# Plain-score bias in 64-row bf16 tiles, three of four gates by Silu, and cross values from 16-bit key and weight parts, in a decoder block on eight cores

### What is the reference?

```python
x = x + self_attn(layernorm(x), Wq, Wk, Wv, Wo)                  # causal, 16 heads
# cross attention, pos = a 128x128 bias per batch element
qp = (layernorm(x) @ Wq.T + bq) * 16 ** -0.5
kp = ctx @ Wk.T + bk
vp = kp @ Wv.T + bv                                              # values come from the projected keys
w = softmax(mask + einsum('bhid,bhjd->bhij', qh, kh) + pos[:, None])
x = x + (w @ vh) @ Wo.T + bo
# FFN: activations rounded to 8-bit steps, weights to -1, 0, 1 times a scale; inner size 1024
gate = silu(bitlinear(layernorm(x), w_gate)); up = bitlinear(layernorm(x), w_up)
x = x + bitlinear(gate * up, w_down)
```

### What does the change do?

Four things. (1) The bias of the cross attention's plain scores is kept in bf16 and added by four matmuls of 64 rows each instead of two of 128 rows in 32-bit; a copy of it with its two halves of rows swapped is made by two DMAs. (2) The weights of the cross values are split into a 16-bit lead (ScalarE) and rest (GpSimd), and the values are projected in three 16-bit products instead of one 32-bit product. (3) For batch elements 1, 2 and 3 the gate is one Silu on ScalarE, written straight to the gate tile; a dummy Silu is called ahead of them; the scales lose the half. Element 0 keeps tanh and the product on VectorE. (4) The order of calls on all four engines, and USES, are changed throughout. The core of the diff:

```diff
+SILU = (1, 2, 3)
-        pos_n, pos_hi, pos_lo = (sb(n, [P, B, T], F32R) for n in ("pos_n", "pos_hi", "pos_lo"))
+        pos_hi, pos_lo = (sb(n, [P, B, T], F32R) for n in ("pos_hi", "pos_lo"))
+        pos_n, pos_sw = (sb(n, [P, B, T], BF16) for n in ("pos_n", "pos_sw"))
...
+            sp.wait_ge(posn_ready, 1)
+            for i in range(2):
+                sp.dma_start(pos_sw[i * R:(i + 1) * R, :, :], pos_n[(1 - i) * R:(2 - i) * R, :, :]).then_inc(possw_in, 16)
...
             def cross_values(j):
                 if j == 0:
-                    pe.wait_ge(k2_full, KT)
-                    pe.wait_ge(w_in["wv2"], 16)
+                    pe.wait_ge(k2_lo, KT)
+                    pe.wait_ge(wv2_lo, 1)
...
                     for kk in range(KT):
-                        last = nc.tensor.matmul(columns("v2", j)[:, i * D:(i + 1) * D], k_full[:, kk, tok], w["wv2"][:, kk, :],
-                                                start=(kk == 0), stop=(kk == KT - 1))
+                        for ks, ws in ((0, 0), (0, 1), (1, 0)):
+                            last = nc.tensor.matmul(columns("v2", j)[:, i * D:(i + 1) * D], part["k2"][:, ks, kk, tok], wv2_parts[:, ws, kk, :],
+                                                    start=(n == 0), stop=(n == 3 * KT - 1))
+                            n += 1
...
                     for half in range(H2):
-                        nc.tensor.matmul(out[half], ident_r[:, :], over_heads(pos_n[:, u % B, :]), start=True, stop=False,
-                                         skip_group_check=True)
+                        for i in range(2):
+                            rows = slice(i * R, (i + 1) * R)
+                            bias, one = (pos_n, IDENT) if i == half else (pos_sw, IDENT_SW)
+                            nc.tensor.matmul(out[i], bf[rows, one:one + P], over_heads(bias[rows, u % B, :]), start=(half == 0),
+                                             stop=False, skip_group_check=True)
...
+            def load_silu():
+                act.wait_ge(const_set, 2)
+                nc.scalar.activation(warm[:, :], ones[:, 0:1], ACT.Silu)
+
+            def gate_silu(b, j):
+                if j == 0:
+                    act.wait_ge(gs_ready, 2 * b + 1)
+                act.wait_ge(gate_ps, 2 * b + j + 1)
+                if b > 0:
+                    products_ready(act, b - 1, j)
+                nc.scalar.activation(gate[j][:, :], columns("gate", b, j), ACT.Silu, scale=gate_scale[:, b:b + 1]).then_inc(silu_done, 1)
...
+                if b in SILU:
+                    nc.vector.tensor_scalar(gate_scale[:, one], amax[:, one], silu_col[:, :], None, ALU.mult).then_inc(gs_ready, 1)
+                    nc.vector.tensor_scalar(prod_scale[:, one], amax[:, one], up_col[:, :], None, ALU.mult).then_inc(gs_ready, 1)
+                    return
```

TensorE's list now begins (the rest is reordered in the same way):

```diff
             turn_rows(0)
+            keys(0)
             queries(0)
-            keys(0)
+            picks("k1", 0)
             turn_rows(1)
             picks("q1", 0)
-            picks("k1", 0)
-            keys(1)
             queries(1)
-            turn_rows(2)
             plain_scores(0, 0)
             plain_scores(0, 1)
...
```

More of the change, by code:

```diff
@@ L95 @@
 USES = (
[8 rows of a table removed]
-    ("turned", 3, 1), ("q2", 1), ("nmT", 4), ("wo", 2), ("wsum", 1), ("pv", 3, 0), ("pick", "q2", 1), ("turned", 4, 0),
[10 rows of a table removed]
+    ("rows", 0), ("k", 0), ("q", 0), ("pick", "k1", 0), ("rows", 1), ("pick", "q1", 0), ("q", 1), ("plain", 0, 0),
+    ("plain", 0, 1), ("k", 1), ("v", 0), ("nmT", 0), ("k2", 0), ("pick", "k1", 1), ("rows", 2), ("turned", 0, 0),
+    ("pick", "q1", 1), ("k2", 1), ("plain", 1, 0), ("rows", 3), ("pv", 0, 0), ("turned", 0, 1), ("plain", 1, 1), ("q", 2),
[4 rows of a table added]
+    ("nmT", 3), ("wo", 1), ("pick", "q2", 0), ("wsum", 1), ("turned", 3, 0), ("plain", 4, 0), ("pv", 2, 1), ("qT", 1),
+    ("turned", 3, 1), ("plain", 4, 1), ("q2", 1), ("yT", 2), ("pv", 3, 0), ("nmT", 4), ("wo", 2), ("pick", "q2", 1),
+    ("turned", 4, 0), ("plain", 5, 0), ("pv", 3, 1), ("qT", 2), ("turned", 4, 1), ("plain", 5, 1), ("yT", 3), ("q2", 2),
+    ("wsum", 2), ("nmT", 5), ("wo", 3), ("pv", 4, 0), ("pick", "q2", 2), ("turned", 5, 0), ("plain", 6, 0), ("pv", 4, 1),
+    ("qT", 3), ("turned", 5, 1), ("plain", 6, 1), ("yT", 4), ("q2", 3), ("pv", 5, 0), ("nmT", 6), ("wo", 4),
+    ("pick", "q2", 3), ("pv", 5, 1), ("turned", 6, 0), ("plain", 7, 0), ("yT", 5), ("turned", 6, 1), ("plain", 7, 1),
[5 rows of a table added]
+    ("cT", 3, 1), ("down", 2), ("down", 3),
 )
@@ L172, in build @@
         sizes, mean_size, inv_size = sb("sizes", [P, 3 * HALVES], F32), sb("mean_size", [P, 3], F32), sb("inv_size", [P, 3], F32)
-        gate_col, prod_col, down_col = (sb(n, [P, 1], F32) for n in ("gate_col", "prod_col", "down_col"))
+        gate_col, silu_col, prod_col, up_col, down_col = (sb(n, [P, 1], F32) for n in ("gate_col", "silu_col", "prod_col", "up_col", "down_col"))
+        warm = sb("warm", [P, 1], F32)
         x, h = sb("x", [P, B, D], F32), sb("h", [P, B, D], F32)
@@ L354, in evacuated, with gates_ready @@
                 pe.wait_ge(d_out, i[0] + 1)
+        def gates_ready(eng, b, j):
+            if b in SILU:
+                eng.wait_ge(silu_done, 2 * SILU.index(b) + j + 1)
+            else:
+                eng.wait_ge(g_done, 2 * b + j + 1)
         def picks_out(pe, n, b):
@@ L724, in _ @@
             turn_rows(0)
+            keys(0)
             queries(0)
-            keys(0)
+            picks("k1", 0)
             turn_rows(1)
             picks("q1", 0)
-            picks("k1", 0)
-            keys(1)
             queries(1)
-            turn_rows(2)
             plain_scores(0, 0)
             plain_scores(0, 1)
[L735 to L738, removed]
+            keys(1)
             self_values(0)
             turn_max(0)
-            keys(3)
+            cross_keys(0)
+            picks("k1", 1)
+            turn_rows(2)
+            turned_scores(0, 0)
             picks("q1", 1)
-            turned_scores(0, 0)
-            self_values(1)
+            cross_keys(1)
             plain_scores(1, 0)
-            cross_keys(0)
-            picks("k1", 2)
+            turn_rows(3)
             weighted_values(0, 0)
@@ L750, in _ @@
             plain_scores(1, 1)
-            cross_keys(1)
-            picks("k1", 3)
+            queries(2)
+            keys(2)
+            turn_max(1)
+            self_values(1)
+            picks("q1", 2)
+            keys(3)
+            turned_scores(1, 0)
+            picks("k1", 2)
+            cross_values(0)
+            weighted_values(0, 1)
+            plain_scores(2, 0)
             queries(3)
-            turn_max(1)
             self_values(2)
[L756 to L761, removed]
             plain_scores(2, 1)
             turned_scores(1, 1)
+            self_values(3)
+            picks("q1", 3)
             weighted_values(1, 0)
+            turn_y(0)
+            sum_sizes(0)
+            turn_max(2)
             project(0)
-            turn_max(2)
+            picks("k1", 3)
+            turned_scores(2, 0)
             cross_values(1)
-            picks("q1", 3)
-            turned_scores(2, 0)
+            plain_scores(3, 0)
+            weighted_values(1, 1)
             turn_query_rows(0)
-            weighted_values(1, 1)
-            plain_scores(3, 0)
+            turned_scores(2, 1)
+            plain_scores(3, 1)
             cross_queries(0)
-            self_values(3)
-            plain_scores(3, 1)
-            turned_scores(2, 1)
             turn_y(1)
             weighted_values(2, 0)
+            turn_max(3)
+            project(1)
             picks("q2", 0)
-            sum_sizes(0)
-            project(1)
-            turn_max(3)
+            sum_sizes(1)
+            turned_scores(3, 0)
+            plain_scores(4, 0)
             weighted_values(2, 1)
-            plain_scores(4, 0)
-            turned_scores(3, 0)
             turn_query_rows(1)
+            turned_scores(3, 1)
+            plain_scores(4, 1)
+            cross_queries(1)
             turn_y(2)
-            plain_scores(4, 1)
-            turned_scores(3, 1)
-            cross_queries(1)
+            weighted_values(3, 0)
             turn_max(4)
             project(2)
-            sum_sizes(1)
-            weighted_values(3, 0)
             picks("q2", 1)
@@ L820, in _ @@
             picks("q2", 3)
+            weighted_values(5, 1)
             turned_scores(6, 0)
-            weighted_values(5, 1)
             plain_scores(7, 0)
+            turn_y(5)
             turned_scores(6, 1)
             plain_scores(7, 1)
+            weighted_values(6, 0)
             turn_ffn_rows(0)
-            weighted_values(6, 0)
-            turn_y(5)
+            project(5)
+            turn_max(7)
+            ups(0, 0)
             gates(0, 0)
-            ups(0, 0)
-            turn_max(7)
-            project(5)
+            turned_scores(7, 0)
             weighted_values(6, 1)
```

(309 more changed lines are left out.)

141 lines of the change are left out of this document (70 added, 71 removed), and 27 rows, old and new, of the table USES.

### What did one profiled run look like?

The page is one execution under the profiler, slowest core; times in us unless marked ns, Lnnn a source line. Parts: engine busy times, 40 slices in busy tenths (PEclk is TensorE's granted clock), DMA queues, the critical chain, the costliest instruction groups (busy, mean ns, idle before and its releaser), DMA issues.

```text
span 125.1 us, 3330 instructions; the slowest of 8 cores (123.1 to 125.1 us)
## 1 busy us (share of the span) xinstructions
PE 104.9 (84%) x1196; PEld 74.4 (59%) x1196; DVE 88.7 (71%) x236; ACT 90.9 (73%) x194; POOL 67.9 (54%) x89
## 2 busy tenths in 40 slices
PE   0299999968999999979999999989998956936651
PEld 0097788534767977856876876866674632512440
DVE  1327985524437857699798796695799999999961
ACT  4124654566797878867969998879896996999850
POOL 5511200604897364736995998867875873340511
PEclk9999999999999999999999999999999999999999
DMA  3989887999306596000000000000000000001012
GB/s 89 172 178 386 231 183 139 273 303 348 131 0 176 112 142 89 0 0 5 0 0 8 0 0 5 0 0 5 3 3 0 5 0 0 0 0 47 0 42 84
DMA packets 5279, 9.88 MB, mean 79 GB/s; under 512 B 1424, under 2 KB 3088, under 8 KB 4752
## 3 DMA queue, kind: packets, MB, share of 16 engines
q1 hardware_dynamic: 4976, 9.61, 30.3%
q10 hardware_dynamic: 288, 0.07, 0.3%
HBM read 8.63 MB, written 1.05 MB: 77 GB/s over the span
## 4 chain that ended last, share of the span: by engine, by line
PE 63%; DVE 18%; issue 9%; ACT 4%; DMA 2%; POOL 1%; DVEq 0%; ACTq 0%; POOLq 0%
PE bank L451 10%; PE pair L494 5%; PE pair L536 5%; PE pair L554 4%; PE pair L560 4%; PE pair L599 3%; PE bank L504 3%; PE bank L647 3%; PE bank L475 3%; PE pair L590 3%; PE bank L516 3%; PE pair L603 3%; PE pair L592 2%; DMA x<-in_x 2%; PE bank L626 2%
## 5 line engine op out<-in xcount | busy, mean ns | idle before, releaser
L1610 POOL TENSOR_TENSOR p_lo<-p_full 128x512 f16<-128x512 f32 x32 | 33.7, 1063 | 21.3 <-ACT p_full L922 21.2
L1263 DVE TENSOR_REDUCE neg_max<-pair 128x8 f32<-128x1024 f32 x16 | 19.5, 1221 | 6.9 <-PE pair L560 6.7
L922 ACT ACTIVATE p_full<-pair 128x512 f32<-128x512 f32 x32 | 18.6, 605 | 3.5 <-PE pair L603 3.3
L900 ACT CAST stack_self<-pair 128x512 f16<-128x512 f32 x14 | 7.6, 591 | 4.0 <-PE pair L494 4.0
L451 PE MATMUL bank<-h_t,wq 128*128 128x128 f32 x64 | 9.8, 301 | 0.5 <-ACT h_t L884 0.5
L1636 POOL TENSOR_TENSOR c<-c,gate 128x512 f32<-128x512 f32 x4 | 5.1, 1274 | 8.8 <-ACT c L996 4.8
L451 PEld LDWEIGHTS bank<-h_t,wq 128*128 128x128 f32 x64 | 8.6, 208 | 1.3 <-ACT h_t L884 0.9
L1616 POOL TENSOR_TENSOR y<-y_sum,l_inv 128x128 f32<-128x128 f32 x14 | 6.7, 483 | 4.5 <-DVE l_inv L1282 4.4
L647 PE MATMUL bank<-wo,yt 128*128 128x256 f32 x32 | 8.5, 389 | 0.1
L536 PE MATMUL pair<-bits 64*128 64x512 bf16 (+1 forms) x64 | 7.9, 325 | 0.0
L599 PE MATMUL pair<-nm_t,head_rows 64*128 64x128 bf16 x128 | 6.5, 217 | 1.5 <-issue 1.5
(11 more groups left out here) (176 smaller groups left out, 311.0 us busy)
## 6 DMA issues: line engine op xcount, KB each, us to landing
raw_gate<-in_gate SPq DMA_DIRECT2D x1, 1024.0 KB, 14.2
raw_up<-in_up SPq DMA_DIRECT2D x1, 1024.0 KB, 16.1
raw_down<-in_down SPq DMA_DIRECT2D x1, 1024.0 KB, 17.7
stack_cross<-parts_k SPq DMA_DIRECT2D x8, 128.0 KB, 4.8
wq<-in_wq SPq DMA_DIRECT2D x2, 256.0 KB, 7.3
wk<-in_wk SPq DMA_DIRECT2D x2, 256.0 KB, 6.8
wv<-in_wv SPq DMA_DIRECT2D x2, 256.0 KB, 8.5
ctx_t<-in_ctx_t SPq DMA_DIRECT2D x1, 512.0 KB, 8.5
```

The costliest lines, as they stand in the source:

```text
L900: nc.scalar.copy(picked(n, b, r), picked_bank(bank[area("pick", n, b)[0] + r])).then_inc(pick_act[n], 1)
L922: nc.scalar.activation(p_full[i % NBUF][:, half * H4:(half + 1) * H4, :], per_head(bank[2 + half]), ACT.Exp).then_inc(exp_done, 1)
L1263: nc.vector.tensor_reduce(nm, pair[first][:, :, :].rearrange("p n (h t) -> p n h t", t=T), AXX, ALU.max, negate=True).then_inc(max_done, 1)
L1610: nc.gpsimd.tensor_tensor(p_lo[i % NBUF][:, own, :], p_full[i % NBUF][:, own, :], leads_of(i)[:, own, :], ALU.subtract).then_inc(pl_done, 1)
```

### How fast was the old version?

| | |
|---|---|
| time, median of 3 runs | 126.8 us (126.59 to 126.89) |
| profiled execution: its time, the span of its slowest core | 126.88 us, 125.1 us |
| spans of the eight cores | 123.1 to 125.1 us |
| mean granted TensorE clock of the eight cores | 0.986 to 1.000 of full speed |
| busy on core 5: TensorE, VectorE, ScalarE, GpSimd | 104.9, 88.7, 90.9, 67.9 us |
| chain that ended last: TensorE, VectorE, ScalarE, DMA | 63%, 18%, 4%, 2% of the span |

### Did it help?

New time over old: 0.9875, so faster.

| | before | changed |
|---|---|---|
| time, median of 4 runs each | 126.84 us (126.59 to 127.13) | 125.45 us (124.91 to 127.72) |
| ratio, 95% interval | | 0.9875 (0.9828 to 0.9923) |
| spans of the cores, profiled run | 123.1 to 125.1 us | 120.1 to 123.9 us |
| median core, profiled run | 124.0 us | 121.0 us |
| busy TensorE, VectorE, ScalarE, GpSimd | 104.9, 88.7, 90.9, 67.9 us | 103.1, 87.7, 92.4, 67.8 us |

In every run the time is 1.8 us above the span of the slowest core.

A forecast was written before the change was run, and what follows sets the result against it. TensorE was taken to bound about 30 to 90 us, VectorE from 100 us on, ScalarE close behind. From 126.8 us, less 1.3 (middle), 2.0 (tail) and 0.9 (start), plus 1.0 (Silu switch): 123.6 us, 121.3 to 126.0 us 8 times in 10.

The forecast's parts named there:

- A stall of 1.54 us at 27 us may shrink: Start: TensorE scores unit 0 ahead of the second keys and third rows, so a TensorE stall there may shrink.
- 0.9 us from an earlier start: Start: scoring unit 0 earlier brings the first maxima earlier; with the stall that may shrink, counted as 0.9 us saved.
- The sum: Whole kernel: 126.8 - 1.3 - 2.0 + 1.0 - 0.9 = 123.6 us.
- TensorE gives back 1.3 us by the narrower bias and values: Middle, all on the chain: bias 0.3 us over eight halves, perhaps as much again for tile switching; values 0.4 us, twice.
- Silu: 2.0 us less 1.0 us for the switch: Tail: six gate products, 4.0 us, leave VectorE, 2.0 us counted on the chain; 1.0 us allowed for ScalarE's switch to Silu.
- The strongest other side, ScalarE sets the tail: Rival: gates wait on ScalarE, the new order opens waits in the middle, 127.6 us; chance of slower by over 0.2%: 0.10.

### Why the prediction had the direction right and the size wrong

I forecast 123.6 us (121.3 to 126.0) from 126.8 us, 3.2 us faster. The kernel took 125.45 us, 1.4 us faster: inside the range, at under half of the step.

The main cause of the measured outcome: a typical core gained about 3 us (median core 124.0 to 121.0 us; core 7, without a stall in either kernel, 123.2 to 120.1 us), and the slowest core, which is the time, did not, since its distance from the median core grew from 1.2 to 2.3 us. On core 2, the slowest, TensorE stood still for 2.06 us at about 29 us, waiting for its own instructions while the DMA engines load the FFN weights, and its first maxima came 1.6 us later than on the fastest core. With those loads cut to a sixteenth no core stalled there, the median core was at 120.8 us, the distance was 1.2 us and the time was 123.73 us, a ratio of 0.9717.

Point by point:

- **"A stall of 1.54 us at 27 us may shrink", and 0.9 us from an earlier start.** This is the step that failed. The stall was read as slack that a better order takes up, but it had no releaser: it was an instruction transfer that came late on one core of eight, and the new order did not remove it. In the changed kernel it struck core 2 with 2.06 us and core 6 with 0.97 us. Nor did the start bring anything: keys are projected first but their weights are loaded second, so that the first projection began at 7.0 to 8.4 us instead of 6.5 to 7.3 us, and on core 7 the first maxima came 0.1 us earlier, those of units 1 and 4 1.2 and 0.2 us later. Loading the keys' weights first brought the starts back to 6.5 to 7.5 us and left the time where it was (ratio 0.9868).
- **The sum was made for one core.** It was taken from the chain of the slowest core and subtracted from the slowest core's time. For the median core it would have come out right (3.0 us against 3.2 us), but by luck. On core 7 the start gave 0.1 us where 0.9 us was counted, the narrower bias and values 2.1 us and not 1.3 us (2.3 us when they were put back alone), the order of the calls 1.0 us ahead of the last exponential where nothing was counted, and the tail nothing where 1.0 us was counted.
- **TensorE gives back 1.3 us by the narrower bias and values.** Right in mechanism, too small: putting both back cost 2.3 us on a core without a stall. The values gave 0.8 us by the pieces of the chain (1.92 and 1.73 us became 1.42 us twice), as counted. The bias was mis-sized: I compared the shortest bias piece, 0.47 us, with 0.43 us, where the eight pieces of core 7 took 0.62 us on average and the keys' product behind each 0.33 us; they became 0.43 and 0.22 us, 0.30 us per half and not 0.04 us, and 2.4 us over eight halves. Not all of it counts: with the bias alone put back into the changed kernel (there 0.34 us per half, 2.7 us in all) a core without a stall took 1.3 us longer to the last exponential. The Trainium skill, "TensorEngine Tiling (Array Packing)", section "Key Properties", says that "changing tiling mode (not just tile) drains the TensorE"; the trace agrees, since the 128-row bias takes 0.66 us right behind 64-row matmuls and 0.47 us right behind a 128-row one, and a 64-row product behind a 128-row bias takes 0.33 us and behind a 64-row bias 0.22 us.
- **Silu: 2.0 us less 1.0 us for the switch.** The switch was nearly well sized: the table load took 1.28 us, where 1.0 us was allowed. The gain in the tail did not come: from the last exponential to the end core 7 took 24.7 us before and 24.8 us in the changed kernel. Silu was needed to keep it there. With tanh and the VectorE products put back into the new order that stage took 29.0 us on core 7 and 28.0 us on a core whose clock stayed at 1.00, and the kernel took 128.23 us (ratio 1.0061), 2.4 us above the changed kernel by the ratios and 3.4 us on the fastest cores. The lower clock is the smaller part of this: the last 6 us of core 7 ran at 0.61 without Silu.
- **The order.** I gave it only the start. With all three parts undone the new order took 131.42 us and its median core ended 2.8 us after the old order's. On core 7 it reached the last exponential 1.0 us sooner after the first maxima (83.1 against 84.1 us) and took 4.2 us longer from there to the end (28.9 against 24.7 us). That run places the gate products anew, so this is an upper bound on what the order costs; Silu takes that cost away, which is why the change as a whole gains ahead of the last exponential and not behind it.
- **The strongest other side, ScalarE sets the tail.** ScalarE did become the fuller engine, 9.97 of 10 us from 100 to 110 us, without making the kernel slower.

Open: how the 1.1 us of wider spread divides between the stall and the uneven start. In the one trace of the changed kernel the slowest core owed 1.6 us of its 3.8 us behind the fastest to its start and the rest to the stall, and another core lost 0.99 us to a later wait of the same kind at 47.6 us. The first maxima of the eight cores lay within 1.6 us of each other, within 1.2 us before. With the loads reduced the distance of slowest from median core fell by 1.1 to 1.4 us in the changed kernel and by 0.7 us in the kernel before, a difference that so few runs do not show clear of noise; and the kernel before with reduced loads and starts spread over 3.2 us had a distance of 2.4 us without any stall. Why the version with tanh gates, with the same first 40 us, had a gap of only 1.2 us in 12 runs is open too.

### What carries over to other kernels?

When the time is that of the slowest core, read all cores before pricing a change: what the change saves on a typical core and what random waits add on the worst are two sums. A gap marked "issue" that sits on different cores in different runs is not slack of the order; look at the instruction queue and at which bulk loads run beside it. Read a gain stage by stage on a core without such waits: here one part of the change only paid for what another had cost. When a pair of matmuls changes its tile shape, price the pair together with the matmul behind it, and take the usual piece, not the shortest.

### What did the runs show of the hardware that was not expected?

- TensorE's instruction blocks (16 KB) come later beside bulk loads. With 3 MB of FFN weights in flight the block began to move between 23.0 and 30.0 us, depending on the core, and TensorE stalled for up to 4.39 us; with a sixteenth of those loads it moved at 20.5 to 23.5 us on all 32 cores of four runs of two kernels, without a stall there.
- A fill of 128x1920 by GpSimd (1.70 us) held a 128x256 VectorE operation that began 0.09 us after it until it was done: 1.75 us instead of 0.41 us. The Trainium skill, "SBUF — State Buffer", section "SBUF: two separate sides", calls the port pair that the two share an exclusive lock held for the whole instruction; the trace agrees.
- The granted clock of TensorE fell to 0.61 in a tail in which TensorE was busy 5.4 of the 10 us before, and stayed at 1.00 in the changed kernel's tail, which was busy 4.99 of 10.1 us. The busy share alone does not tell the two apart.
